# Query copies split between ScalarE and DVE, and two score steps issued ahead of two transposes, in a decoder layer on eight cores

## The chip, the cores and the metric

The kernel runs on all 8 cores of one Trainium2 chip. Each core computes two of the sixteen sequences with its own copy of the program, and the cores don't talk to each other. The time is the device time of the slowest core, in microseconds (us). TensorE is called PE here, VectorE DVE, ScalarE ACT and GpSimd POOL. A change of less than 2% is about what a measurement of this kernel can't tell from none.

## The reference

One decoder layer with three residual blocks, each followed by a layer norm. The part that matters here is the second block, attention of the 64 rows of a sequence over 128 keys (64 context rows and the 64 own rows), with 16 query heads that share 4 key and value heads:

```python
hidden = jnp.concatenate([context, latents], axis=1)
q = (latents @ Wq.T).reshape(b, q_len, H, HD)        # H = 16, HD = 96
k = (hidden @ Wk.T).reshape(b, s_len, KV, HD)        # KV = 4
v = (hidden @ Wv.T).reshape(b, s_len, KV, HD)
scores = jnp.einsum('bkgqd,bksd->bkgqs', q, k) / sqrt(HD)    # q grouped into KV x G, G = 4
attn = softmax(scores)
out = jnp.einsum('bkgqs,bksd->bkgqd', attn, v)
return out.reshape(b, q_len, H * HD) @ Wo.T
```

Ahead of it stands an autocorrelation block (done with Fourier matrices on PE), and behind it a gated feed-forward block with low-rank additions.

## The kernel before

Everything of a core fits on the chip at once: 128 rows (2 sequences of 64), 512 columns, all weights in SBUF. Nothing is looped over tiles; each engine has one written-out list of steps, and semaphores order the engines against one another. A wait stands in the list where it was written, and what is behind it on that engine waits too.

The attention runs over the four key heads v = 0 to 3. For each v the steps are these (the name is that of the helper in the code):

- `queries(v)` on PE: the projection of four query heads, 12 matmuls of 128x128 in f32 (L251), into the PSUM bank `q_b[v % 2]`. A column block m of 128 rows holds head m in its rows 0 to 95, and a third of head 3 in its rows 96 to 127.
- `queries_out(v)` on ACT, for v = 1 to 3: the copies from PSUM to the tile `QC`, scaled by 1/sqrt(96): two pieces of 96 rows (L616) and three pieces of 32 rows (L618), which gather head 3. The semaphore is `q_out`. For v = 0 DVE does it (L811, L812).
- `score(v)` on PE (L354): needs all of `QC`, and for v >= 2 the bank of scores free (`p_normed`); it signals `s_ps`.
- `row_max(v)` on DVE (L819), then `exp_scores(v)` on ACT (L626), then `normalise(v)` on DVE (a reciprocal L824 and a product L827 into `PX`, signalled by `p_normed`).
- `turn_probs(v)` on PE (L363): four transposes of `PX`; then `probs_out(v)` on DVE (L834) copies them to `PT`; then `attend(v)` on PE (L372).
- `heads_hi(v)` and `heads_lo(v)` on DVE (L848, L850; L857, L859): the upper and lower parts of the heads' output, in f32r, each one piece of 96 rows and three pieces of 32 rows.
- `project_out(v, m)` and `finish_out(3)` on PE (L377): the output projection in three passes. The last passes wait for `ot_lo`, which `heads_lo(3)` signals, and behind them DVE folds the result into the rows (L886) and the feed-forward block begins.

ACT also rounds the weights of the output projection, one set for each v (`round_out`, L608), and POOL works out their lower parts from that (L712). The DVE list after the last query copy of v = 0 is: `row_max(0)`, `normalise(0)`, `probs_out(0)`, `row_max(1)`, `normalise(1)`, `heads_hi(0)`, `row_max(2)`, `probs_out(1)`, `heads_lo(0)`, `normalise(2)`, `heads_hi(1)`, `row_max(3)`, `probs_out(2)`, `heads_lo(1)`, `normalise(3)`, `heads_hi(2)`, `probs_out(3)`, `heads_lo(2)`, `heads_hi(3)`, `heads_lo(3)`.

Of the kernel before, what the change touches and what calls it, by code (L numbers as in the profile page):

```python
# [10 lines left out]
ALU = mybir.AluOpType  # L11
ACT = mybir.ActivationFunctionType
AX = mybir.AxisListType

P = 128
CORES = 8
B, S, D = 16, 64, 512
BC = B // CORES
ROWS = BC * S
KD = D // P  # L20
H, KV, HD = 16, 4, 96
G = H // KV
CH = G * HD // P
HPC = P - HD
# [9 lines left out]
SCALE = float(np.float32(1.0) / np.sqrt(np.float32(HD)))  # L34
# [45 lines left out]
def decoder_layer(nc, xT, ctxT, wkT, wvT, wqT, woT, w13, w2T, a13, b13, a2, fwd_even, fwd_odd, inv_even, inv_odd, consts, out):  # L80
    ctx = ExitStack()
    with ctx:
        def sb(name, shape, dt=F32):
            return ctx.enter_context(nc.sbuf_tensor(name, [P] + shape, dt))
# [4 lines left out]
        def sem(name):  # L89
            return ctx.enter_context(nc.semaphore(name))  # L90
# [32 lines left out]
        with ExitStack() as front:  # L123
# [20 lines left out]
        QC = sb("QC", [2, BC, G, S])  # L144
# [10 lines left out]
        q_b, s_b, pt_b, pv_b, wo_acc = bk[0:2], [bk[2], bk[5]], bk[3], [bk[6], bk[0], bk[6], bk[1]], [bk[4], bk[7]]  # L155
# [16 lines left out]
        ones_set, diag_done, rstd_ps, x1n_out, x1r_ps, x1r_out = (  # L172
            sem("ones_set"), sem("diag_done"), sem("rstd_ps"), sem("x1n_out"), sem("x1r_ps"), sem("x1r_out"))
        kx_ps, vx_ps, kx_out, vx_out = sem("kx_ps"), sem("vx_ps"), sem("kx_out"), sem("vx_out")
        q_ps, q_out, s_ps, max_ready, exped, p_normed = (
            sem("q_ps"), sem("q_out"), sem("s_ps"), sem("max_ready"), sem("exped"), sem("p_normed"))
        pt_ps, pt_out, pv_ps, ot_hi, ot_lo, wo_ps = sem("pt_ps"), sem("pt_out"), sem("pv_ps"), sem("ot_hi"), sem("ot_lo"), sem("wo_ps")
        wv_hi, wv_lo, x1_hi, x1_lo = sem("wv_hi"), sem("wv_lo"), sem("x1_hi"), sem("x1_lo")
        wo_hi, wo_lo, w13_hi, w13_lo = sem("wo_hi"), sem("wo_lo"), sem("w13_hi"), sem("w13_lo")
# [45 lines left out]
        def _(pe):  # L225
# [19 lines left out]
            def project_t(dst, wts, act, done, chunks=range(CH), pairs_out=None):  # L245

                for m in chunks:
                    for i, k in enumerate((0, 3, 1, 2)):
                        if pairs_out and m == 0 and i % 2 == 0:
                            pe.wait_ge(pairs_out, 1 + i // 2)  # L250
                        ins = pe.matmul(dst[:, m * P:(m + 1) * P], wts[:, k, m * P:(m + 1) * P], act[:, k, :],  # L251
                                        start=i == 0, stop=i == KD - 1)
                if m == CH - 1:
                    ins.then_inc(done, 1)
# [62 lines left out]
            for half in range(2):  # L317
                for im in range(2):
                    ins = pe.matmul(even_b[:, half * ROWS:(half + 1) * ROWS], IT[:, 2 * half + im], PR[:, 0, im, :], start=im == 0, stop=im == 1)  # L319
# [17 lines left out]
            def queries(v):  # L337
                pe.wait_ge(loaded[f"wq{v}"], 16)
                if v >= 2:
                    pe.wait_ge(q_out, v - 1)  # L340
                project_t(q_b[v % 2], WQ[:, v], X1N, q_ps)

            def score(v):
                pe.wait_ge(kc_out, 2)
                pe.wait_ge(kx_out, 1 if v < KV - 1 else 2)
                pe.wait_ge(q_out, v + 1)
                if v == 1:
                    pe.wait_ge(kx_out, 2)
                if v >= 2:
                    pe.wait_ge(p_normed, v - 1)  # L350
                for u in range(4):
                    b, j = divmod(u, 2)
                    q = QC[0:HD, v % 2, b, 2 * j:2 * j + 2, :].rearrange("p a b -> p (a b)")
                    ins = pe.matmul(s_b[v % 2][:, u * P:(u + 1) * P], q, KC[0:HD, v, 2 * b:2 * b + 2].rearrange("p a b -> p (a b)"),  # L354
                                    start=True, stop=True)
                ins.then_inc(s_ps, 1)

            def turn_probs(v):
                pe.wait_ge(p_normed, v + 1)
                if v >= 1:  # L360
                    pe.wait_ge(pt_out, v)
                for u in range(4):
                    ins = pe.transpose(pt_b[:, u * P:(u + 1) * P], PX[:, v % 2, u, :], EYE)  # L363
                ins.then_inc(pt_ps, 1)

            def attend(v):
                pe.wait_ge(pt_out, v + 1)
                pe.wait_ge(kx_out, 2)
                if v == 2:
                    pe.wait_ge(ot_lo, 1)  # L370
                for b in range(BC):
                    ins = pe.matmul(pv_b[v][0:HD, b * 2 * P:(b + 1) * 2 * P], VB[:, b, v * HD:(v + 1) * HD],  # L372
                                    PT[:, v % 2, 2 * b:2 * b + 2, :].rearrange("p a b -> p (a b)"), start=True, stop=True)
                ins.then_inc(pv_ps, 1)
# [43 lines left out]
            for k in range(KD):  # L418
                ins = pe.transpose(x1r_b[:, k * P:(k + 1) * P], X1N[:, k, :], EYE)
# [9 lines left out]
            turn_probs(0)  # L429
            score(1)  # L430
            queries(2)
            pe.wait_ge(vx_out, 1)
            attend(0)
            turn_probs(1)
            score(2)
            queries(3)
            attend(1)
            turn_probs(2)
            score(3)
            pe.wait_ge(x1r_out, 1)  # L440
            project_out(0, 0)
            project_out(0, 1)
# [27 lines left out]
            for k in range(KD):  # L470
                ins = pe.transpose(x2_b[:, k * P:(k + 1) * P], XN2[:, k * P:(k + 1) * P], EYE)
# [22 lines left out]
            for k in range(KD):  # L494
                ins = pe.matmul(lora_b[0:LP, 0:ROWS], A13[:, k, :], X2T[:, k, :], start=k == 0, stop=k == KD - 1)  # L495
# [48 lines left out]
        def _(act):  # L544
# [65 lines left out]
            def queries_out(v):  # L610
                act.wait_ge(q_ps, v + 1)
                if v >= 2:
                    act.wait_ge(s_ps, v - 1)
                act_dst = QC[:, v % 2]
                for b in range(BC):
                    act.activation(act_dst[0:HD, b, 0:CH, :], q_b[v % 2][0:HD, 0:CH * P].rearrange("p (m b s) -> p b m s", m=CH, b=BC)[:, b], ACT.Copy, scale=SCALE)  # L616
                for m in range(CH):
                    ins = act.activation(act_dst[HPC * m:HPC * (m + 1), :, CH, :],  # L618
                                         q_b[v % 2][HD:P, m * P:(m + 1) * P].rearrange("p (b s) -> p b s", b=BC), ACT.Copy, scale=SCALE)
                ins.then_inc(q_out, 1)  # L620

            def exp_scores(v):
# [12 lines left out]
            for b in range(BC):  # L635
                ins = act.activation(VB[S * (1 - b):S * (2 - b), b, :], vproj[S * b:S * (b + 1), 0:KV * HD], ACT.Copy)
# [4 lines left out]
            for v in range(1, KV):  # L641
                queries_out(v)
                round_out(v)
                if v == 1:
                    act.wait_ge(vx_ps, 1)
                    for b in range(BC):
                        r = slice(S * b, S * (b + 1))
                        ins = act.activation(VB[r, b, :], vproj[r, 0:KV * HD], ACT.Copy)
# [77 lines left out]
        def _(dve):  # L726
# [10 lines left out]
            def link(ins):  # L737
                mark(ins)
                settle()
# [68 lines left out]
            rb = RB[:].rearrange("p (b s) -> p b s", b=BC)  # L808
            for m in range(CH):
                src = q_b[0][:, m * P:(m + 1) * P].rearrange("p (b s) -> p b s", b=BC)  # L810
                dve.tensor_tensor(QC[0:HD, 0, :, m, :], src[0:HD], rb[0:HD], ALU.mult)  # L811
                ins = dve.tensor_tensor(QC[HPC * m:HPC * (m + 1), 0, :, CH, :], src[HD:P], rb[HD:P], ALU.mult)  # L812
            ins.then_inc(q_out, 1)

            def row_max(v):
                dve.wait_ge(s_ps, v + 1)
                if v >= 2:
                    dve.wait_ge(exped, v - 1)
                dve.tensor_reduce(nb[:, v % 2, :], s_b[v % 2][:].rearrange("p (u k) -> p u k", u=4), AX.X, ALU.max,  # L819
                                  negate=True).then_inc(max_ready, 1)  # L820

            def normalise(v):
                dve.wait_ge(exped, v + 1)
                link(dve.reciprocal(rc[:, v % 2, :], sm[:, v % 2, :]))  # L824
                if v >= 2:
                    dve.wait_ge(pt_ps, v - 1)
                dve.tensor_tensor(PX[:, v % 2], s_b[v % 2][:].rearrange("p (u k) -> p u k", u=4),  # L827
                                  rc[:, v % 2, :].unsqueeze(2).to_broadcast([P, 4, P]), ALU.mult).then_inc(p_normed, 1)

            def probs_out(v):  # L830
                dve.wait_ge(pt_ps, v + 1)
                if v >= 2:
                    dve.wait_ge(pv_ps, v - 1)
                dve.tensor_copy(PT[:, v % 2], pt_b[:].rearrange("p (u r) -> p u r", u=4)).then_inc(pt_out, 1)  # L834
# [18 lines left out]
            def heads_lo(v):  # L853

                dve.wait_ge(ot_hi, v + 1)
                src, hi, lo = heads(v)
                dve.tensor_tensor(lo[0:HD], src[0:HD, 0:CH], hi[0:HD].bitcast(F32), ALU.subtract)  # L857
                for m in range(CH):
                    ins = dve.tensor_tensor(lo[HD:P, m], src[HPC * m:HPC * (m + 1), CH], hi[HD:P, m].bitcast(F32), ALU.subtract)  # L859
                ins.then_inc(ot_lo, 1)  # L860

            row_max(0)
            normalise(0)
            probs_out(0)
            row_max(1)
            normalise(1)
            heads_hi(0)
            row_max(2)
            probs_out(1)
            heads_lo(0)  # L870
            normalise(2)
            heads_hi(1)
            row_max(3)
# [120 lines left out]
```

## Time and profile before

| what | value |
|---|---|
| time, median of 3 runs | 83.11 us (82.42 to 83.65) |
| time of the profiled execution | 83.51 us |
| its span on core 6, the slowest | 81.7 us |
| spans of the other seven cores | 79.0 to 80.1 us |

The span is the time from the first to the last instruction of a core; the time of the execution holds 1.8 us more, which lies around the program. Core 6 is longer than the others by a stretch before the attention begins; the steps from there on stand at the same distances from each other on the other cores. All times in the rows are microseconds from the start of core 6's span.

### The profile page before, as it was taken

The page shows a single profiled execution, that of the slowest core. Times are in us where ns is not written, and L with a number is a line of the kernel's source. Part 1 is how long each engine was busy: PE and PEld are TensorE (multiplying, and loading weights), DVE is VectorE, ACT ScalarE, POOL GpSimd, SP SyncE. Part 2 cuts the span into 40 slices and gives each one's busy share as a digit, 9 for nine tenths or more (in the row PEclk, how much of TensorE's full clock was granted, in tenths as well). Part 3 has the DMA queues.
Part 4 walks back from the last instruction along what each step waited for, and adds up shares of the span by engine and source line. Part 5 has one row for each costly group of instructions (what it writes and reads, how often), then busy time and mean ns, then how long its engine had stood idle before and what let it go on. Part 6 is the DMA issues. An engine that isn't in the chain of part 4 may idle for free.

```text
span 81.7 us, 1311 instructions; the slowest of 8 cores (79.0 to 81.7 us)
## 1 busy us (share of the span) xinstructions
PE 71.6 (88%) x468; PEld 60.5 (74%) x469; DVE 43.2 (53%) x113; ACT 37.9 (46%) x101; POOL 32.9 (40%) x26
## 2 busy tenths in 40 slices
PE   4965999998899999999998999999999999997200
PEld 1254974997798977999987969898985999984000
DVE  1110019839303900341547997999968736792750
ACT  6001063412307359699889679994003237231000
POOL 7700010030719931950970972999940030300020
PEclk9999999999999999999999999999999999999955
DMA  2898999999999999599999820000000000000003
GB/s 15 291 119 257 307 297 316 324 343 310 313 313 334 342 337 352 160 285 283 280 275 369 352 79 5 0 8 0 0 0 0 0 0 0 0 0 0 8 0 128
DMA packets 3858, 13.90 MB, mean 170 GB/s; under 512 B 908, under 2 KB 1548, under 8 KB 3596
## 3 DMA queue, kind: packets, MB, share of 16 engines
q1 hardware_dynamic: 3708, 13.68, 54.8%
q10 hardware_dynamic: 144, 0.13, 0.5%
q8 instruction: 4, 0.07, 0.3%
q14 instruction: 2, 0.02, 0.1%
HBM read 13.42 MB, written 0.26 MB: 167 GB/s over the span
## 4 chain that ended last, share of the span: by engine, by line
PE 64%; issue 12%; DMA 8%; DVE 7%; ACT 2%; POOL 1%; SPq 1%; POOLq 1%; DVEq 0%
PE bank L251 14%; PE bank L377 11%; DMA FT<-in_fwd_odd 8%; PE bank L281 5%; PE bank L354 5%; PE bank L265 3%; PE bank L481 3%; PE bank L259 3%; PE bank L372 2%; PE bank L363 2%; PE bank L235 1%; PE bank L319 1%; PE bank L230 1%; POOL HS L721 1%; PE bank L495 1%
## 5 line engine op out<-in xcount | busy, mean ns | idle before, releaser
L712 POOL TENSOR_TENSOR WOL<-WO,WOH 128x1536 fp32r<-128x1536 f32 x4 | 13.8, 3451 | 10.9 <-ACT WOH L608 10.9
L281 PE MATMUL bank<-BUSY 128*128 128x512 bf16 x23 | 7.7, 493 | 1.3 <-DVE BUSY L755 1.2
L251 PE MATMUL bank<-XT,WQ 128*128 128x128 f32 x72 | 8.5, 275 | 0.0
L251 PEld LDWEIGHTS bank<-XT,WQ 128*128 128x128 f32 x72 | 8.3, 192 | 0.0
L693 POOL TENSOR_TENSOR RSTD<-vh,CONSTS 128x1 f32<-128x1 f32 x3 | 1.7, 556 | 15.1 <-DVE vh L748 12.9
L377 PE MATMUL bank<-WOH,OTH 128*128 128x256 f32 x24 | 6.3, 299 | 0.0
L715 POOL TENSOR_TENSOR W13L<-W,WKVR 128x688 fp32r<-128x688 f32 (+1 forms) x2 | 6.3, 3144 | 0.0
L281 PEld LDWEIGHTS bank<-BUSY 128*128 128x128 bf16 x24 | 2.7, 121 | 4.7 <-issue 2.4
L626 ACT ACTIVATE bank<-bank,nb 128x128 f32<-128x128 f32 x16 | 5.4, 338 | 1.7 <-DVE nb L819 1.7
L608 ACT ACTIVATE WOH<-WO 128x1536 fp32r<-128x1536 f32 x4 | 5.9, 1485 | 0.1
L377 PE MATMUL bank<-WOL,OTH 128*128 128x256 f32 x24 | 5.9, 281 | 0.0
L819 DVE TENSOR_REDUCE nb<-bank 128x4 f32<-128x512 f32 x4 | 2.8, 692 | 5.8 <-PE bank L354 5.8
L377 PE MATMUL bank<-WOH,OTL 128*128 128x256 f32 x24 | 5.3, 284 | 0.0
L354 PE MATMUL bank<-KC,QC 96*128 96x128 f32 x32 | 4.4, 279 | 0.4 <-ACT QC L618 0.3
L377 PEld LDWEIGHTS bank<-WOH,OTH 128*128 128x128 f32 x24 | 4.3, 189 | 0.3 <-issue 0.3
L354 PEld LDWEIGHTS bank<-KC,QC 96*128 96x128 f32 x32 | 3.9, 191 | 0.8 <-issue 0.8
L377 PEld LDWEIGHTS bank<-WOL,OTH 128*128 128x128 f32 x24 | 4.2, 188 | 0.0
L554 ACT ACTIVATE SQ<-bank 128x256 f32<-128x256 f32 x2 | 0.8, 383 | 7.5 <-PE bank L230 4.9
L765 DVE TENSOR_TENSOR CORR<-TE,bank 128x129 f32<-128x129 f32 x1 | 0.3, 291 | 7.5 <-PE bank L298 7.5
L372 PE MATMUL bank<-PT,VB 128*96 128x256 f32 x16 | 4.2, 384 | 0.0
L377 PEld LDWEIGHTS bank<-WOH,OTL 128*128 128x128 f32 x24 | 3.9, 188 | 0.2 <-DVE OTL L859 0.2
L834 DVE COPY PT<-bank 128x512 f32<-128x512 f32 x4 | 2.7, 686 | 2.1 <-PE bank L363 2.0
(177 smaller groups left out, 171.3 us busy)
## 6 DMA issues: line engine op xcount, KB each, us to landing
WQ<-in_wqT SPq DMA_DIRECT2D x4, 768.0 KB, 15.7
WO<-in_woT SPq DMA_DIRECT2D x4, 768.0 KB, 22.6
W<-in_w SPq DMA_DIRECT2D x1, 1376.0 KB, 10.7
A<-in_a SPq DMA_DIRECT2D x1, 1376.0 KB, 11.8
WKV<-in_wkT SPq DMA_DIRECT2D x1, 768.0 KB, 9.5
WKV<-in_wvT SPq DMA_DIRECT2D x1, 768.0 KB, 11.6
W<-in_w2T SPq DMA_DIRECT2D x1, 768.0 KB, 12.8
CONSTS<-in_consts SPq DMA_DIRECT2D x1, 261.0 KB, 6.6
```

The source lines that it names most:

```text
L251: ins = pe.matmul(dst[:, m * P:(m + 1) * P], wts[:, k, m * P:(m + 1) * P], act[:, k, :], start=i == 0, stop=i == KD - 1)
L259: ins = pe.matmul(kproj[:, m * P:(m + 1) * P], WK[:, j, m * P:(m + 1) * P], CTX[:, j, :], start=j == 0, stop=j == KD - 1)
L281: pe.matmul(dst[:], BUSY[:, 0:P], BUSY[:], start=True, stop=True)
L354: ins = pe.matmul(s_b[v % 2][:, u * P:(u + 1) * P], q, KC[0:HD, v, 2 * b:2 * b + 2].rearrange("p a b -> p (a b)"), start=True, stop=True)
L372: ins = pe.matmul(pv_b[v][0:HD, b * 2 * P:(b + 1) * 2 * P], VB[:, b, v * HD:(v + 1) * HD], PT[:, v % 2, 2 * b:2 * b + 2, :].rearrange("p a ...
L377: return pe.matmul(wo_acc[n][:, 0:HALF], heads[:, v % 2, m, :], wts[:, v, m, n * HALF:(n + 1) * HALF], start=start, stop=stop)
L608: act.activation(WOH[:, v], WO[:, v], ACT.Copy).then_inc(wo_hi, 1)
L626: ins = act.activation(s_b[v % 2][:, u * P:(u + 1) * P], s_b[v % 2][:, u * P:(u + 1) * P], ACT.Exp, bias=nb[:, v % 2, u:u + 1], accum_out= ...
L712: pool.tensor_tensor(WOL[:, v], WO[:, v], WOH[:, v].bitcast(F32), ALU.subtract).then_inc(wo_lo, 1)
L715: pool.tensor_tensor(W13L[:, q], W13[:, q], W13H[:, q].bitcast(F32), ALU.subtract).then_inc(w13_lo, 1)
L819: dve.tensor_reduce(nb[:, v % 2, :], s_b[v % 2][:].rearrange("p (u k) -> p u k", u=4), AX.X, ALU.max, negate=True).then_inc(max_ready, 1)
L834: dve.tensor_copy(PT[:, v % 2], pt_b[:].rearrange("p (u r) -> p u r", u=4)).then_inc(pt_out, 1)
```

## The change

The three 32-row pieces of the query copies of v = 1, 2 and 3 leave ACT and become three DVE instructions each, in a new helper `queries_rest(v)` with a semaphore of its own, `q_rest`. The score steps wait for both semaphores, and so do the projections that write the bank again. On DVE the new helper stands behind `normalise(0)` for v = 1, behind `row_max(1)` for v = 2, and behind `heads_lo(0)` for v = 3. For v = 0 DVE now does its three 96-row pieces first. On PE `score(2)` changes places with `turn_probs(1)`, and `score(3)` with `turn_probs(2)`.

```diff
             def score(v):
                 pe.wait_ge(q_out, v + 1)
+                pe.wait_ge(q_rest, v + 1)
...
             attend(0)
+            score(2)
             turn_probs(1)
-            score(2)
             queries(3)
             attend(1)
+            score(3)
             turn_probs(2)
-            score(3)
             pe.wait_ge(x1r_out, 1)
...
                 for b in range(BC):
-                    act.activation(act_dst[0:HD, b, 0:CH, :], ..., ACT.Copy, scale=SCALE)
-                for m in range(CH):
-                    ins = act.activation(act_dst[HPC * m:HPC * (m + 1), :, CH, :], ..., ACT.Copy, scale=SCALE)
+                    ins = act.activation(act_dst[0:HD, b, 0:CH, :], ..., ACT.Copy, scale=SCALE)
                 ins.then_inc(q_out, 1)
...
+            def queries_rest(v):
+
+                dve.wait_ge(q_ps, v + 1)
+                if v >= 2:
+                    dve.wait_ge(s_ps, v - 1)
+                for m in range(CH):
+                    src = q_b[v % 2][:, m * P:(m + 1) * P].rearrange("p (b s) -> p b s", b=BC)
+                    ins = dve.tensor_scalar(QC[HPC * m:HPC * (m + 1), v % 2, :, CH, :], src[HD:P], SCALE, None, ALU.mult)
+                ins.then_inc(q_rest, 1)
...
             row_max(0)
             normalise(0)
+            queries_rest(1)
             probs_out(0)
             row_max(1)
+            queries_rest(2)
             normalise(1)
             heads_hi(0)
             row_max(2)
             probs_out(1)
             heads_lo(0)
+            queries_rest(3)
             normalise(2)
```

On DVE, between `row_max(1)` and `row_max(3)`, the list of the kernel before reads as follows. `nb` is written by the row maximum, `rc` and `PX` by `normalise`, `OTH` by `heads_hi`, `PT` by `probs_out`, `OTL` by `heads_lo`.

```order
L819 TENSOR_REDUCE nb<-bank 128x4 [waits s_ps]
L824 RECIPROCAL rc<-sm 128x4 [waits exped]
L827 TENSOR_TENSOR PX<-bank,rc 128x512 [waits dve_chain]
L848 CAST OTH<-bank 96x384 [waits pv_ps]
L850 CAST OTH<-bank 32x128 x3
L819 TENSOR_REDUCE nb<-bank 128x4 [waits exped,s_ps]
L834 COPY PT<-bank 128x512 [waits pt_ps]
L857 TENSOR_TENSOR OTL<-bank,OTH 96x384 [waits ot_hi]
L859 TENSOR_TENSOR OTL<-bank,OTH 32x128 x3
L824 RECIPROCAL rc<-sm 128x4 [waits exped]
```

The same stretch of DVE in the changed kernel, whose line numbers are higher by 12 here:

```order
L831 TENSOR_REDUCE nb<-bank 128x4 [waits s_ps]
L824 TENSOR_SCALAR QC<-bank 32x2x64 [waits s_ps,q_ps]
L824 TENSOR_SCALAR QC<-bank 32x2x64 x2
L836 RECIPROCAL rc<-sm 128x4 [waits exped]
L839 TENSOR_TENSOR PX<-bank,rc 128x512 [waits dve_chain]
L860 CAST OTH<-bank 96x384 [waits pv_ps]
L862 CAST OTH<-bank 32x128 x3
L831 TENSOR_REDUCE nb<-bank 128x4 [waits exped,s_ps]
L846 COPY PT<-bank 128x512 [waits pt_ps]
L869 TENSOR_TENSOR OTL<-bank,OTH 96x384 [waits ot_hi]
L871 TENSOR_TENSOR OTL<-bank,OTH 32x128 x3
L824 TENSOR_SCALAR QC<-bank 32x2x64 [waits s_ps,q_ps]
```

Three `QC` pieces now stand between the row maximum and the reciprocal of `normalise(1)`, and three more between `heads_lo(0)` and `normalise(2)`.

On PE, from the end of `attend(0)` to the begin of `queries(3)`, before:

```order
L372 MATMUL bank<-PT,VB 96x256
L363 MATMUL bank<-CONSTS,PX 128x128 [waits pt_out,p_normed]
L363 MATMUL bank<-CONSTS,PX 128x128 x3
L354 MATMUL bank<-KC,QC 128x128 [waits q_out,p_normed,kx_out,kc_out]
L354 MATMUL bank<-KC,QC 128x128 x3
L251 MATMUL bank<-XT,WQ 128x128 [waits q_out,in_wq3]
```

And in the changed kernel:

```order
L374 MATMUL bank<-PT,VB 96x256
L356 MATMUL bank<-KC,QC 128x128 [waits q_rest,q_out,p_normed,kx_out,kc_out]
L356 MATMUL bank<-KC,QC 128x128 x3
L365 MATMUL bank<-CONSTS,PX 128x128 [waits pt_out,p_normed]
L365 MATMUL bank<-CONSTS,PX 128x128 x3
L251 MATMUL bank<-XT,WQ 128x128 [waits q_rest,q_out,in_wq3]
```

The score step with its waits now stands ahead of the four transposes of `PX`; the same exchange is made once more behind `attend(1)`.

## Rows read from the trace of the kernel before

**Rows 1.** The page, first part: busy time of each engine.

```profile
PE 71.6 (88%) x468; PEld 60.5 (74%) x469; DVE 43.2 (53%) x113; ACT 37.9 (46%) x101; POOL 32.9 (40%) x26
```

**Rows 2.** Chain of waits, around the second score: start us, us, what.

```profile
43.20 0.28 ACT QC L618
43.48 0.25 issue
...
44.90 0.69 DVE nb L819
```

**Rows 3.** DVE in order of time: start us, us, operation, idle before and releaser.

```profile
35.78 0.69 DVE L827 TENSOR_TENSOR PX<-bank,rc 128x512 f32<-128x512 f32 x1
38.51 0.69 DVE L834 COPY PT<-bank 128x512 f32<-128x512 f32 x1 [2.04 <-PE bank L363]
...
41.77 0.18 DVE L824 RECIPROCAL rc<-sm 128x4 f32<-128x4 f32 x1 [1.67 <-ACT bank L626]
...
42.95 0.55 DVE L848 CAST OTH<-bank 96x384 fp32r<-96x384 f32 x1 [0.28 <-PE bank L372]
43.52 0.89 DVE L850 CAST OTH<-bank 32x128 fp32r<-32x128 f32 x3
44.90 0.69 DVE L819 TENSOR_REDUCE nb<-bank 128x4 f32<-128x512 f32 x1 [0.49 <-PE bank L354]
45.50 0.68 DVE L834 COPY PT<-bank 128x512 f32<-128x512 f32 x1
46.10 0.54 DVE L857 TENSOR_TENSOR OTL<-bank,OTH 96x384 fp32r<-96x384 f32 x1
46.66 0.89 DVE L859 TENSOR_TENSOR OTL<-bank,OTH 32x128 fp32r<-32x128 f32 x3
47.58 0.18 DVE L824 RECIPROCAL rc<-sm 128x4 f32<-128x4 f32 x1
47.79 0.69 DVE L827 TENSOR_TENSOR PX<-bank,rc 128x512 f32<-128x512 f32 x1
48.44 0.55 DVE L848 CAST OTH<-bank 96x384 fp32r<-96x384 f32 x1
...
50.39 0.69 DVE L819 TENSOR_REDUCE nb<-bank 128x4 f32<-128x512 f32 x1 [0.49 <-PE bank L354]
...
59.51 0.89 DVE L859 TENSOR_TENSOR OTL<-bank,OTH 32x128 fp32r<-32x128 f32 x3
```

**Rows 4.** PE in order of time: transposes, scores, queries, last projection passes.

```profile
37.88 0.60 PE L363 MATMUL bank<-CONSTS,PX 128*128 128x128 f32 x4
38.31 1.06 PE L354 MATMUL bank<-KC,QC 96*128 96x128 f32 x8
...
42.75 0.64 PE L363 MATMUL bank<-CONSTS,PX 128*128 128x128 f32 x4
43.73 1.13 PE L354 MATMUL bank<-KC,QC 96*128 96x128 f32 x8 [0.34 <-ACT QC L618]
44.70 2.84 PE L251 MATMUL bank<-XT,WQ 128*128 128x128 f32 x24
47.38 1.03 PE L372 MATMUL bank<-PT,VB 128*96 128x256 f32 x4
...
60.45 0.62 PE L377 MATMUL bank<-WOH,OTL 128*128 128x256 f32 x3
```

**Rows 5.** ACT in order of time: the two 96-row copies of v = 2.

```profile
42.09 0.54 ACT L616 ACTIVATE QC<-bank 96x192 f32<-96x192 f32 x2 [0.35 <-PE bank L251]
```

**Rows 6.** The tile QC: duration ns min/median/max, first and last start.

```profile
L618 ACT ACTIVATE QC<-bank x9: 269/271/273, 36.5 to 48.7; 32x128 f32<-32x128 f32 x9
...
L812 DVE TENSOR_TENSOR QC<-bank,RB x3: 291/293/296, 27.2 to 28.4; 32x128 f32<-32x128 f32 x3
```

**Rows 7.** Two stretches: busy us (count) of PE, PEld, DVE, ACT, POOL; clock.

```profile
45.00:50.00 5.00, 4.84 (x38) 4.10 (x38) 4.75 (x12) 3.87 (x14) 3.44 (x1) 1.00 0.43 178
...
75.00:81.70 6.70, 1.10 (x4) 0.68 (x4) 2.70 (x8) 0.00 (x0) 0.55 (x1) 0.72 0.13 42
```

More of the change, by code:

```diff
@@ L174, in decoder_layer @@
         kx_ps, vx_ps, kx_out, vx_out = sem("kx_ps"), sem("vx_ps"), sem("kx_out"), sem("vx_out")
-        q_ps, q_out, s_ps, max_ready, exped, p_normed = (
-            sem("q_ps"), sem("q_out"), sem("s_ps"), sem("max_ready"), sem("exped"), sem("p_normed"))
+        q_ps, q_out, q_rest, s_ps, max_ready, exped, p_normed = (
+            sem("q_ps"), sem("q_out"), sem("q_rest"), sem("s_ps"), sem("max_ready"), sem("exped"), sem("p_normed"))
         pt_ps, pt_out, pv_ps, ot_hi, ot_lo, wo_ps = sem("pt_ps"), sem("pt_out"), sem("pv_ps"), sem("ot_hi"), sem("ot_lo"), sem("wo_ps")
@@ L340, in queries @@
                     pe.wait_ge(q_out, v - 1)
+                    pe.wait_ge(q_rest, v - 1)
                 project_t(q_b[v % 2], WQ[:, v], X1N, q_ps)
@@ L615, in queries_out @@
                 for b in range(BC):
-                    act.activation(act_dst[0:HD, b, 0:CH, :], q_b[v % 2][0:HD, 0:CH * P].rearrange("p (m b s) -> p b m s", m=CH, b=BC)[:, b], ACT.Copy, scale=SCALE)
-                for m in range(CH):
-                    ins = act.activation(act_dst[HPC * m:HPC * (m + 1), :, CH, :],
-                                         q_b[v % 2][HD:P, m * P:(m + 1) * P].rearrange("p (b s) -> p b s", b=BC), ACT.Copy, scale=SCALE)
+                    ins = act.activation(act_dst[0:HD, b, 0:CH, :], q_b[v % 2][0:HD, 0:CH * P].rearrange("p (m b s) -> p b m s", m=CH, b=BC)[:, b], ACT.Copy, scale=SCALE)
                 ins.then_inc(q_out, 1)
@@ L810, in _ @@
                 src = q_b[0][:, m * P:(m + 1) * P].rearrange("p (b s) -> p b s", b=BC)
-                dve.tensor_tensor(QC[0:HD, 0, :, m, :], src[0:HD], rb[0:HD], ALU.mult)
+                ins = dve.tensor_tensor(QC[0:HD, 0, :, m, :], src[0:HD], rb[0:HD], ALU.mult)
+            ins.then_inc(q_out, 1)
+            for m in range(CH):
+                src = q_b[0][:, m * P:(m + 1) * P].rearrange("p (b s) -> p b s", b=BC)
                 ins = dve.tensor_tensor(QC[HPC * m:HPC * (m + 1), 0, :, CH, :], src[HD:P], rb[HD:P], ALU.mult)
-            ins.then_inc(q_out, 1)
+            ins.then_inc(q_rest, 1)
[3 more added lines that the diff above has]
+                    dve.wait_ge(s_ps, v - 1)
+                for m in range(CH):
+                    src = q_b[v % 2][:, m * P:(m + 1) * P].rearrange("p (b s) -> p b s", b=BC)
+                    ins = dve.tensor_scalar(QC[HPC * m:HPC * (m + 1), v % 2, :, CH, :], src[HD:P], SCALE, None, ALU.mult)
+                ins.then_inc(q_rest, 1)
             def row_max(v):
```

## The prediction, made before the changed kernel ran

> **What bounds the kernel now.** I read the page first. PE is busy 71.6 of 81.7 us and DVE only 43.2 [rows 1], which invites the reading that PE is the bound and DVE has room. That is an average over the whole span, so the next view is the chain of waits around the steps that the change touches. There the score of v = 2 (L354, which starts at 43.73 [rows 4]) is released by the last 32-row copy of ACT, which ends at 43.48, with 0.25 us of issue between; and from that score the chain doesn't go on along PE but to DVE's row maximum at 44.90 [rows 2].
>
> So I read DVE in order of time [rows 3]. A row without a bracket started without any idle time before it. From the row maximum at 44.90 on there is one bracket alone, the 0.49 us ahead of the row maximum at 50.39; from 50.39 to the end of the last lower part (59.51 + 0.89 = 60.40) DVE never waits. The last passes of the output projection on PE start at 60.45 [rows 4], 0.05 us behind that end. Hence in the 15 us from 44.90 on, the end is set by a DVE list that is full but for 0.49 us, though DVE is at 53% over the span. PE's matmuls look dense beside it only because the two lists are nearly of one length.
>
> **The change, part by part.** *ACT loses three copies for each v.* Each takes 0.271 us [rows 6], three with their gaps some 0.83, nine in all. ACT's end counted ahead of the score of v = 2. Elsewhere the step behind the copies that anyone is waiting for is the exponentials, and those wait for DVE's row maximum, so the time that ACT saves is worth nothing by itself.
>
> *DVE gets three instructions for each v.* The nearest rows are DVE's own: three 32x128 pieces out of PSUM take 0.89 us, and the next one starts 0.92 after the first (46.66 to 47.58) [rows 3]; the query pieces of v = 0 took 0.293 each [rows 6]. I take 0.92 for a group of three. The lower bound is another pair of rows: the copy at 45.50 starts 0.60 after a row maximum that is 0.69 long, so neighbours can overlap by 0.09. If every piece did, a group would cost 0.92 - 3 x 0.09 = 0.65. The upper bound is taken below, as a rival.
>
> The three pieces are written to partitions 0, 32 and 64, and read from 96. The rows of `OTL` and `OTH`, whose start partitions alternate in the same way, show no overlap: 0.30 from piece to piece. The Trainium skill ("VectorE: DVE Perf Modes", section "Two Vector instructions with no wait between them") says that an instruction is held until all earlier ones are finished when its input or its output starts in another group of 32 partitions than the last one did. By that rule the groups cost 0.92, and not 0.65; the trace agrees.
>
> *The first group, v = 1, is free.* It follows the product that ends at 36.47, and DVE idles for 2.04 us before the copy at 38.51 [rows 3]. 0.92 fits in. If that cover were gone it would be 0.92 more.
>
> *The second group, v = 2, stands ahead of `normalise(1)`.* It needs the projection of v = 2, whose end releases ACT at 42.09 [rows 5], so DVE starts it there and not at 41.77, where the reciprocal started [rows 3]. Behind it are queued, without a wait that isn't already met: `normalise(1)` and `heads_hi(0)` (its input was there at 42.95), and then `row_max(2)`. By the distances of rows 3: group 0.92 (to 43.01), reciprocal 0.21 and product 0.65 (47.58 to 48.44; to 43.87), `heads_hi` 1.48 (0.57 from 42.95 to 43.52, and 0.91; to 45.35). `row_max(2)` starts at 45.35 and not at 44.90: **0.45 late**.
>
> *PE in the meantime.* With the pieces on DVE the score of v = 2 can start at 42.09 + 0.89 + 0.05 = 43.03, and not at 43.73. It then takes 0.97 to the next step (43.73 to 44.70 [rows 4]), up to 44.00, and the transposes wait for the product (ready at 43.91, so for nothing). They take 0.43 until the next step (37.88 to 38.31 [rows 4]), and `queries(3)` starts at about 44.45 and not at 44.70: PE gains 0.25 us. That is what the exchange of the steps hides: the product is 1.2 us later than before, and costs PE nothing here. `row_max(2)` has its score at about 44.2, long before 45.35. The gain of PE doesn't reach DVE.
>
> *The third group, v = 3, stands in the full list.* From `row_max(2)` at 45.35: row maximum 0.60, copy 0.60, `heads_lo(0)` 0.56 + 0.92 (to 48.03), the group 0.92 (to 48.95; its input, the projection that now ends near 47.3, is there), `normalise(2)` 0.86 (to 49.81), `heads_hi(1)` 1.48 (to 51.29). `row_max(3)` starts at **51.29, and not at 50.39**. As a sum: 0.45 late, + 0.92 for the group, - 0.49, as the idle time ahead of `row_max(3)` is used up, is 0.88; with the rounding of the steps 0.90. The exponentials between come 0.45 later and are still done before `normalise(2)`, which comes 1.37 later.
>
> *The score of v = 3 on PE* now waits for the third group: `attend(1)` starts 0.25 earlier than 47.38 [rows 4] and is through by 48.15, the pieces are done at 48.92. PE stands for 0.8 us, and `score(3)` is done by 50.1, which is 1.2 before `row_max(3)` is ready for it. The transposes behind it end at about 50.4, and the output projection of v = 0 starts 0.25 later than before. It has slack there: nothing behind it is wanted by DVE before 54.8.
>
> *Behind 50.39* DVE's list is unchanged and has no idle time to absorb anything, so all of it moves by 0.90: the last lower part ends at 61.30, and the last passes of PE, the fold and the feed-forward block follow at their old distances. ACT's and POOL's weight roundings come earlier by the pieces saved and have their room. Sum: **+0.90 us** on core 6. The profiled execution of 83.51 would be 84.4; the median, 0.40 below it, goes from 83.11 to **84.0**.
>
> **The rivals.** *PE is the bound after all.* For it: PE's 88%, and the gap before the score of v = 2, which the change closes. It would hold if DVE's row maxima were not next in the chain. Then only PE's gain counts: 0.25 us at `queries(3)`, at most the 0.55 that PE stands before the score (43.73 - 42.75 - 0.43 [rows 4]). That gives 82.9, or 82.6 at the best. Against it: rows 2 and 3. Chance 0.08.
>
> *The pieces overlap as other neighbours do.* Two groups at 0.65: row maximum 2 is 0.18 late, and the sum is 0.90 - 2 x 0.27 = 0.36, or 83.5. Against it are the unoverlapped pieces of rows 3. Chance 0.08.
>
> *Two engines at one bank.* ACT's 96-row copies and DVE's pieces now read the same PSUM bank from 42.09 on. If one had to stand aside, DVE's group would start behind ACT's 0.54 us [rows 5], and again partly for v = 3: 0.90 + 0.54 = 1.44, or 84.6. They read different partitions, 0 to 95 and 96 to 127. The Trainium skill ("PSUM — Partial Sum Buffer", section "PSUM bank collisions raise a hardware error") has it that accesses to one bank in different groups of 32 partitions may happen at the same time. By that rule this rival costs nothing; no row here shows it. Chance 0.09.
>
> *The other side: slower by more than 2%.* The one mechanism is PE's clock. PE will stand 0.8 us before `score(3)`, where it was busy 4.84 of 5 us [rows 7]. The clock was 1.00 there; it fell only where PE had run dry at the end, 0.72 over the last stretch [rows 7]. If it fell to the lower level, half of the full one, in the new gap and stayed there for the next 4 us of the full PE list, these would take 4 us more. By the times above PE leads DVE by 1.2 us at `row_max(3)`, which would hide as much: 84.0 + 2.8 = 86.8. It decides once PE loses more than that 1.2 us. The waits of this kernel inside the attention are all short and left the clock at 1.00, so I give it 0.04.
>
> The order of both kernels shows that the pieces do move and that the scores do change places, so "the change does nothing" isn't a case.
>
> **How the numbers follow.** The DVE list carries 0.71, for 84.0; its bounds are +0.7 to +1.1, from 0.86 to 0.95 for a group and a start 0.1 either way. The other cases give 82.9, 83.5, 84.6 and 86.8. The range takes in the first of them only at its edge, and the spread of medians of such a kernel, some half a microsecond (the three runs before lie between 82.42 and 83.65): 83.0 to 84.9. 2% is 1.7 us: slower than 84.8 needs the clock, or the bank with a bad spread, 0.07; faster than 81.4 has no case but chance, 0.02; within 2% has the rest, 0.91.
>
> **What would show it.** In the profile after: DVE without idle from about 42.1 to 61.3 on core 6's scale, the row maximum of v = 3 0.9 us later against `queries(2)`' end than now; the group of three at 0.92; the score of v = 2 released by DVE and about 0.7 earlier; `queries(3)` 0.25 earlier; a new PE wait of 0.8 us for `QC` ahead of the score of v = 3; and the last passes 0.05 behind the last lower part, still. It is wrong if brackets stand in DVE's list between 45 and 61, if the pieces take less than 0.25 each, or if PE's last passes wait for something else than `OTL`.

## The result, and the profile after

The changed kernel is slower by 0.9%: a median of 83.70 us (83.20 to 84.66, 22 runs) beside 83.29 us for the kernel before in the same session (22 runs). The ratio is 1.009, with a 95% interval of 1.006 to 1.012, which is 0.5 to 1.0 us. The ratios and intervals, here and below, are taken over the executions in the faster of the two states in which a program on eight cores runs, so 1.009 isn't the ratio of the two medians, which is 1.005. The prediction had +0.9 us and 84.0. Its range, 83.0 to 84.9, holds 83.70, but it holds the 83.29 of the kernel before too, so a median inside it says little by itself: the weight lies on the interval of the ratio and on the traces.

The page of the profiled execution, first part. It is again core 6 whose rows are shown.

```profile
span 80.8 us, 1315 instructions; the slowest of 8 cores (80.3 to 80.9 us)
...
PE 68.8 (85%) x469; PEld 57.9 (72%) x469; DVE 45.7 (57%) x122; ACT 35.2 (44%) x92; POOL 32.9 (41%) x26
```

Its span is shorter than the 81.7 of before, though the kernel is slower. That is the stretch ahead of the attention, which differs from one execution to the next and from core to core: two profiles must be laid over each other at a common event. I use the start of `attend(0)`, since PE comes to it through an unbroken list in both: 41.88 before and 40.11 after, so that 1.77 is to be added to the rows below to compare them with [rows 3, 4].

DVE in order of time, the rows that answer to [rows 3]:

```profile
34.01 0.69 DVE L839 TENSOR_TENSOR PX<-bank,rc 128x512 f32<-128x512 f32 x1
34.73 0.91 DVE L824 TENSOR_SCALAR QC<-bank 32x128 f32<-32x128 f32 x3
36.74 0.69 DVE L846 COPY PT<-bank 128x512 f32<-128x512 f32 x1 [1.10 <-PE bank L365]
...
40.31 0.91 DVE L824 TENSOR_SCALAR QC<-bank 32x128 f32<-32x128 f32 x3 [1.99 <-PE bank L251]
41.25 0.18 DVE L836 RECIPROCAL rc<-sm 128x4 f32<-128x4 f32 x1
41.46 0.69 DVE L839 TENSOR_TENSOR PX<-bank,rc 128x512 f32<-128x512 f32 x1
42.07 0.55 DVE L860 CAST OTH<-bank 96x384 fp32r<-96x384 f32 x1
42.63 0.89 DVE L862 CAST OTH<-bank 32x128 fp32r<-32x128 f32 x3
43.55 0.69 DVE L831 TENSOR_REDUCE nb<-bank 128x4 f32<-128x512 f32 x1
...
46.23 0.91 DVE L824 TENSOR_SCALAR QC<-bank 32x128 f32<-32x128 f32 x3
47.16 0.18 DVE L836 RECIPROCAL rc<-sm 128x4 f32<-128x4 f32 x1
...
49.46 0.69 DVE L831 TENSOR_REDUCE nb<-bank 128x4 f32<-128x512 f32 x1
...
58.58 0.89 DVE L871 TENSOR_TENSOR OTL<-bank,OTH 32x128 fp32r<-32x128 f32 x3
```

There is no bracket from 41.25 to the last lower part: the list has no idle time left, where before it had 0.49 us ahead of each of two row maxima. `row_max(2)` is at 43.55 + 1.77 = 45.32, 0.42 later than 44.90. `row_max(3)` is at 51.23, 0.84 later than 50.39; and the last lower part is 0.84 later as well. Nothing behind absorbs it.

PE in order of time, the rows that answer to [rows 4]:

```profile
40.11 1.03 PE L374 MATMUL bank<-PT,VB 128*96 128x256 f32 x4
41.48 1.13 PE L356 MATMUL bank<-KC,QC 96*128 96x128 f32 x8 [0.34 <-DVE QC L824]
42.44 0.61 PE L365 MATMUL bank<-CONSTS,PX 128*128 128x128 f32 x4
42.89 2.84 PE L251 MATMUL bank<-XT,WQ 128*128 128x128 f32 x24
45.56 1.03 PE L374 MATMUL bank<-PT,VB 128*96 128x256 f32 x4
47.39 1.13 PE L356 MATMUL bank<-KC,QC 96*128 96x128 f32 x8 [0.80 <-DVE QC L824]
...
59.53 0.62 PE L379 MATMUL bank<-WOH,OTL 128*128 128x256 f32 x3
```

The new wait of 0.80 us stands ahead of the score of v = 3, as forecast. The last passes start 0.06 behind the end of the last lower part (58.58 + 0.89 = 59.47). The chain of waits has in the attention DVE's pieces and reciprocal, where before the second score was released by ACT [rows 2]:

```profile
46.84 0.30 DVE QC L824
47.13 0.03 issue
47.16 0.19 DVE rc L836
...
59.53 1.33 PE bank L379 x9
```

**A measure that is finer than the device time.** From the start of `attend(0)` to the start of the last passes it is 60.45 - 41.88 = 18.57 us before and 59.53 - 40.11 = 19.42 us after, on core 6. I read the same two starts on all eight cores: 18.56 to 18.58 before, 19.40 to 19.42 after. The stretch holds all that was changed apart from v = 1, and it differs by 0.02 between cores, where the spans of the cores in the profile of before lie between 79.0 and 81.7. I call it the attention stretch. It says +0.85 us.

### The profile page after: what moved, and what is told of

Its sections match the earlier page's. It is cut to its first block, busy times and chain, and to the rows that moved or that the text cites. A ratio compares the mean times of both kernels' runs of the same rounds, so it can differ in the third digit from the quotient of the medians.

```text
span 80.8 us, 1315 instructions; the slowest of 8 cores (80.3 to 80.9 us)
## 1 busy us (share of the span) xinstructions
PE 68.8 (85%) x469; PEld 57.9 (72%) x469; DVE 45.7 (57%) x122; ACT 35.2 (44%) x92; POOL 32.9 (41%) x26
## 4 chain that ended last, share of the span: by engine, by line
PE 49%; DVE 19%; issue 15%; DMA 8%; SPq 2%; POOL 1%; POOLq 1%; ACT 1%; DVEq 1%
PE bank L251 14%; PE bank L379 9%; DMA CONSTS<-in_consts 8%; PE bank L265 3%; PE bank L483 3%; PE bank L356 2%; DVE QC L824 2%; PE bank L281 2%; DVE OTH L862 2%; DVE OTL L871 2%; DVE PT L846 2%; SPq L194 2%; PE bank L319 1%; PE bank L374 1%; DVE OTH L860 1%
## 5 line engine op out<-in xcount | busy, mean ns | idle before, releaser
L281 PE MATMUL bank<-BUSY 128*128 128x512 bf16 x24 | 7.2, 453 | 1.2 <-DVE BUSY L754 1.2
L824 DVE TENSOR_SCALAR QC<-bank 32x128 f32<-32x128 f32 x9 | 2.6, 294 | 2.1 <-PE bank L251 2.0
L251 PE MATMUL bank<-X1T,WQ 128*128 128x128 f32 x24 | 3.3, 281 | 0.3 <-DVE X1T L797 0.3
L658 ACT ACTIVATE XN<-ROWSB,m 128x512 f32<-128x512 f32 x1 | 0.7, 723 | 6.6 <-DVE m L905 6.6
```

The costliest lines, as they stand in the source:

```text
L281: pe.matmul(dst[:], BUSY[:, 0:P], BUSY[:], start=True, stop=True)
L824: ins = dve.tensor_scalar(QC[HPC * m:HPC * (m + 1), v % 2, :, CH, :], src[HD:P], SCALE, None, ALU.mult)
```

## The experiments

All ratios are to the kernel before, run on the same chip in the same session, with 95% intervals. The attention stretch is that of the profiled execution; its eight cores agree to 0.02 us, but for 0.05 us in swap_only and probs_act, 0.09 us in probs_act_base, and v3_twice.

| kernel | ratio | interval | attention stretch, us |
|---|---|---|---|
| before | 1 | | 18.57 |
| the change | 1.009 | 1.006 to 1.012 | 19.42 |
| pieces_only | 1.0136 | 1.0082 to 1.0191 | 19.92 |
| swap_only | 1.0027 | 0.9993 to 1.0062 | 19.01 |
| v3_on_act | 0.9995 | 0.9954 to 1.0036 | 18.54 |
| v3_twice | 1.0256 | 1.0199 to 1.0313 | 20.34 or 20.92 |
| v1_twice | 1.0129 | 1.0078 to 1.0180 | 19.41 |
| wait_last | 1.0062 | 1.0023 to 1.0100 | 19.40 |
| probs_act | 0.9952 | 0.9906 to 0.9997 | 18.10 |
| probs_act_base | 0.9927 | 0.9890 to 0.9964 | 18.26 |
| probs_act_waits | 0.9931 | 0.9885 to 0.9977 | 17.99 |
| base_waits | 0.9914 | 0.9880 to 0.9947 | 18.15 |

Against the 2% of the first section, all of these kernels count as the same as the kernel before except v3_twice, where the interval reaches from 2.0 to 3.1% and the verdict stays open. The narrower intervals and the stretch are what the readings below rest on.

### The two halves of the change

The theory was that the DVE list is the bound, the rival that PE is. The first two kernels do one half of the change each.

```diff
# pieces_only, against the change
             attend(0)
-            score(2)
             turn_probs(1)
+            score(2)
             queries(3)
             attend(1)
-            score(3)
             turn_probs(2)
+            score(3)
```

> The changed kernel with both scores back behind the transposes, as in the kernel before; the 32-row pieces stay on DVE. Theory (the DVE list is the bound): score of v = 2 now waits behind a product that is 1.2 us late, queries(3) starts 0.65 us later than before, and DVE gets idle time again ahead of row_max(2) and row_max(3). Sum by the distances of the trace of before: row_max(3) 1.2 us late, so 1.2 us slower than before (ratio 1.014) and 0.35 slower than the change. Rival (PE is the bound): the same 0.65 at queries(3) and nothing more, ratio 1.008.

Measured: 1.0136, and 1.35 us in the attention stretch (1.2 expected). The exchange of the steps is therefore worth 0.50 us once the pieces are on DVE (19.92 against 19.42). DVE of this kernel, core 1, shows idle time ahead of the row maxima again, 0.28 us, and PE stands for a product. The first fence is DVE, the second PE; the product that ends at 42.64 is the one that PE waits for at 42.70:

```profile
41.95 0.69 DVE L839 TENSOR_TENSOR PX<-bank,rc 128x512 f32<-128x512 f32 x1
...
44.29 0.69 DVE L831 TENSOR_REDUCE nb<-bank 128x4 f32<-128x512 f32 x1 [0.28 <-PE bank L356]
```

```profile
42.70 0.66 PE L365 MATMUL bank<-CONSTS,PX 128*128 128x128 f32 x4 [1.07 <-DVE PX L839]
...
48.87 0.66 PE L365 MATMUL bank<-CONSTS,PX 128*128 128x128 f32 x4 [1.08 <-DVE PX L839]
```

The rival's 1.008 lies just outside the interval, and the trace is at 1.35 and not 0.65.

```diff
# swap_only, against the kernel before
             attend(0)
-            turn_probs(1)
             score(2)
+            turn_probs(1)
             queries(3)
             attend(1)
-            turn_probs(2)
             score(3)
+            turn_probs(2)
```

> The kernel before with only the two scores moved ahead of the transposes; the 32-row pieces stay on ACT. Theory: the score of v = 2 starts as before (43.73, released by ACT) and the transposes behind it come 0.4 later, so queries(3) starts 0.43 later, and the same again at v = 3. PE falls 0.8 us behind at attend(3) while DVE falls 0.4 behind: PE is then the bound, +0.6 us, ratio 1.007. Rival (the exchange is what costs in the change, the pieces are free): +0.9, ratio 1.010 or more.

Measured: 1.0027 and 0.44 us, less than the 0.6 I had. `row_max(2)` is on time and `row_max(3)` 0.44 late, about as worked out. PE isn't the bound at the end: its last passes start 0.06 behind the last lower part (58.55 + 0.89 = 59.44; 59.50). I had let PE fall behind by all it lost at the two scores, and forgotten that it had short waits of its own between the projection passes, which took up the rest. But up to `row_max(3)` it is PE that counts here: nothing is added to DVE's list, it still has 0.49 us of idle time ahead of either row maximum, and the 0.44 by which the score of v = 3 comes later on PE reaches the end in full. Neither half is a gain alone, and the exchange loses where ACT does the pieces, since PE then stands 0.82 us for them twice:

```profile
42.34 1.13 PE L354 MATMUL bank<-KC,QC 96*128 96x128 f32 x8 [0.82 <-ACT QC L618]
...
48.27 1.13 PE L354 MATMUL bank<-KC,QC 96*128 96x128 f32 x8 [0.82 <-ACT QC L618]
```

### One group at a time

```diff
# v3_on_act, against the change
                 ins.then_inc(q_out, 1)
+                if v == KV - 1:
+                    for m in range(CH):
+                        ins = act.activation(act_dst[HPC * m:HPC * (m + 1), :, CH, :], ..., ACT.Copy, scale=SCALE)
+                    ins.then_inc(q_rest, 1)
...
             heads_lo(0)
-            queries_rest(3)
             normalise(2)
```

> The changed kernel, but the three pieces of v = 3 are done by ACT again behind its two 96-row copies (signalled by q_rest); the pieces of v = 1 and 2 stay on DVE and both scores stay ahead. Theory: the group of 0.92 in the full part of the DVE list is what costs; row_max(2) is 0.43 late and that is absorbed by the 0.49 of idle time ahead of row_max(3). row_max(3) is on time within 0.05, PE 0.1 late: ratio 1.001 to the kernel before, 0.8 us faster than the change. Rival (what costs is the delayed normalise(1) or the exchange at v = 3, not the group): stays at about 1.008.

Measured: 0.9995 and 18.54, 0.03 less than before. This is the experiment that places the loss. With one group of three instructions taken out of DVE's list, all of the 0.85 is gone, while the delayed `normalise(1)` and both exchanges are still there. The row maxima show it, core 0:

```profile
44.13 0.69 DVE L836 TENSOR_REDUCE nb<-bank 128x4 f32<-128x512 f32 x1
...
49.16 0.69 DVE L836 TENSOR_REDUCE nb<-bank 128x4 f32<-128x512 f32 x1
```

They are 5.03 apart; in the change 49.46 - 43.55 = 5.91, and before 5.49 with 0.49 of idle time in it [rows 3].

```diff
# v3_twice, against the change (XTRA is a spare tile)
             def queries_rest(v):
...
+                if v == 3:
+                    for m in range(CH):
+                        src = q_b[v % 2][:, m * P:(m + 1) * P].rearrange("p (b s) -> p b s", b=BC)
+                        dve.tensor_scalar(XTRA[HPC * m:HPC * (m + 1), m], src[HD:P], SCALE, None, ALU.mult)
```

> The changed kernel, with three more DVE pieces of the same kind ahead of those of v = 3, written to a spare tile. Theory: 0.92 more in the full part of the DVE list, all of it on the path: ratio 1.020 to the kernel before, 1.8 us slower, and PE waits 1.7 us for QC ahead of the score of v = 3. Rival (PE is the bound, or the DVE list has slack): less than half of it, ratio under 1.015.

Measured: 1.0256, more than expected, though the interval just holds the 1.020, and there are two answers in one execution. On cores 1, 3, 6 and 7 the attention stretch is 20.34 or 20.35, 0.92 to 0.93 more than in the change: the length of the group, to the hundredth. On cores 0, 2, 4 and 5 it is 20.91 to 20.93, another 0.58. Core 4, in three stretches; the columns are busy time and count of PE, PEld, DVE, ACT and POOL, then the granted clock:

```profile
46.00:49.30 3.30, 1.57 (x11) 1.15 (x10) 3.14 (x10) 2.37 (x4) 1.52 (x1) 1.00 0.53 133
49.80:53.00 3.20, 3.20 (x18) 3.20 (x17) 3.11 (x8) 1.86 (x9) 3.05 (x2) 0.51 0.00 0
54.00:55.00 1.00, 1.00 (x9) 0.92 (x9) 0.53 (x1) 0.98 (x2) 0.47 (x1) 1.00 0.06 16
```

And PE of the same core: the wait ahead of the score is now 1.73 us, and the passes behind it start 0.21 apart, where they start 0.12 apart in the stretch after (54.62 to 54.74). The last fence is DVE of this core:

```profile
48.34 1.13 PE L357 MATMUL bank<-KC,QC 96*128 96x128 f32 x8 [1.73 <-DVE QC L829]
...
50.27 0.41 PE L380 MATMUL bank<-WOH,OTH 128*128 128x256 f32 x1
50.49 0.41 PE L380 MATMUL bank<-WOL,OTH 128*128 128x256 f32 x1
...
54.62 0.28 PE L380 MATMUL bank<-WOH,OTH 128*128 128x256 f32 x1
54.74 0.28 PE L380 MATMUL bank<-WOL,OTH 128*128 128x256 f32 x1
```

```profile
54.47 0.55 DVE L865 CAST OTH<-bank 96x384 fp32r<-96x384 f32 x1 [0.47 <-PE bank L375]
```

This is the clock rival, at twice the gap. Behind the wait of 1.73 us PE worked from 48.34 on, at first still at 2.4 GHz (the stretch up to 49.30 has 1.00), and then the clock fell to 1.2 GHz. PE came to `attend(2)` 13.28 us behind `attend(0)` on this core, and 11.73 us behind it on core 1, which kept its clock: 1.55 us lost, of which about 1.0 was hidden, and DVE's `heads_hi(2)` waited 0.47 us for the rest. The other four cores had the same wait of 1.73 us and kept the clock at 1.00; what decides between them is not shown. In the change itself, with a wait of 0.80 us, the clock was 1.00 on every core from 40 to 75 us.

The Trainium skill ("TensorE: Matmul & The Clock Gate", "Part 1: The HAM clock gate (the "warmup" mystery)") gives the gate two states in its table, half rate when idle and full rate when busy. By that the granted clock should read 0.50 where it has fallen and 1.00 elsewhere; the trace agrees, with 1.00 in two of the rows above and 0.51 in the one between, whose first 0.1 us lie ahead of the fall.

```diff
# v1_twice, against the change
+                if v == 1:
+                    for m in range(CH):
+                        src = q_b[v % 2][:, m * P:(m + 1) * P].rearrange("p (b s) -> p b s", b=BC)
+                        dve.tensor_scalar(XTRA[HPC * m:HPC * (m + 1), m], src[HD:P], SCALE, None, ALU.mult)
```

> The changed kernel, with three more DVE pieces of the same kind ahead of those of v = 1, written to a spare tile. Theory: they fall into DVE's idle time ahead of probs_out(0), 1.10 us in the profile of the change, and cost nothing: ratio 1.008 to 1.009 as the change. Rival (any added DVE work costs by its length): 1.020, as with the pieces doubled at v = 3.

Measured: 1.0129, between the two, and the interval holds both 1.009 and 1.018. The trace settles it. The attention stretch is unchanged at 19.41, but ahead of it, from the product with the ones (L413 in the kernel before) to `attend(0)`, all cores have 16.91 to 16.92 us, where those of all the other kernels have 16.55 to 16.60: 0.35 us. I had named the wrong cover. The pieces of v = 1 aren't wanted by `probs_out(0)` but by the score of v = 1, which comes 0.2 us before. Core 6:

```profile
36.46 0.91 DVE L829 TENSOR_SCALAR QC<-bank 32x128 f32<-32x128 f32 x3
37.55 0.69 DVE L851 COPY PT<-bank 128x512 f32<-128x512 f32 x1 [0.19 <-PE bank L366]
```

```profile
36.92 0.60 PE L366 MATMUL bank<-CONSTS,PX 128*128 128x128 f32 x4
37.62 1.13 PE L357 MATMUL bank<-KC,QC 96*128 96x128 f32 x8
```

The doubled pieces end at 37.37, and the score starts 0.25 later, at 37.62, instead of 0.43 behind the transposes at 37.35. That is 0.27 of the 0.35 us; the rest is that the score, behind a wait, takes 0.97 us to the next step and not 0.90. In the change the single group ends at 35.64 and the score starts at 36.53, so there it is free, as measured: 16.56 to 16.59.

### The handover to the score

In the change the score of v = 2 starts 0.26 us behind the end of the pieces (40.31 + 0.91 = 41.22; 41.48), and for v = 3 it is 0.25. I had taken 0.05.

```diff
# wait_last, against the change
                 pe.wait_ge(q_out, v + 1)
-                pe.wait_ge(q_rest, v + 1)
                 if v == 1:
                     pe.wait_ge(kx_out, 2)
                 if v >= 2:
                     pe.wait_ge(p_normed, v - 1)
+                pe.wait_ge(q_rest, v + 1)
```

> The changed kernel, with the wait for q_rest moved behind all the other waits of the score step. In the profile of the change the score starts 0.26 us behind the end of the last piece, though the transposes start 0.05 behind theirs. If the waits written behind the late one cost that, the score of v = 2 and 3 starts 0.2 us earlier behind its piece and queries(3) too; otherwise 0.26 stays. By the theory that DVE's list is the bound the time is that of the change either way, ratio 1.008 to 1.009; if PE were the bound it would be 0.2 to 0.4 us less.

Core 6, DVE's pieces of v = 2 and the two scores:

```profile
40.86 0.91 DVE L824 TENSOR_SCALAR QC<-bank 32x128 f32<-32x128 f32 x3 [1.99 <-PE bank L251]
```

```profile
41.91 1.13 PE L356 MATMUL bank<-KC,QC 96*128 96x128 f32 x8 [0.23 <-DVE QC L824]
...
47.82 1.13 PE L356 MATMUL bank<-KC,QC 96*128 96x128 f32 x8 [0.80 <-DVE QC L824]
```

The score now starts 0.14 behind the pieces (41.77 to 41.91) and no longer 0.26. In this step a single wait written behind the one that comes last, and met long before, cost 0.12 us. That is no price of every such wait, for the transposes have one too:

```python
            def turn_probs(v):
                pe.wait_ge(p_normed, v + 1)
                if v >= 1:
                    pe.wait_ge(pt_out, v)
```

In pieces_only the wait for `p_normed` is the one that comes last, the one for `pt_out` stands behind it, and still they start 0.06 us behind the product (42.64 to 42.70). What sets the two steps apart, and with it the other 0.09 us of the score, stays open. The attention stretch is 19.40, as before, since DVE is the bound. The ratio of 1.0062 is lower than that of the change, but the intervals overlap and the stretch doesn't move, so I take it for the same.

### Giving DVE room

In the change ACT stands for DVE's row maxima ahead of the exponentials: 1.08 us for v = 1, 2.05 for v = 2 and 1.84 for v = 3. The copies of the turned probabilities, 0.60 in DVE's list, fit there.

```diff
# probs_act, against the change; probs_act_base is the same, against the kernel before
+            def probs_out(v):
+                act.wait_ge(pt_ps, v + 1)
+                if v >= 2:
+                    act.wait_ge(pv_ps, v - 1)
+                act.activation(PT[:, v % 2], pt_b[:].rearrange("p (u r) -> p u r", u=4), ACT.Copy).then_inc(pt_out, 1)
...
+                if v > 1:
+                    probs_out(v - 1)
                 exp_scores(v)
             act.activation(W13H[:, 1:], W13[:, 1:], ACT.Copy).then_inc(w13_hi, 1)
+            probs_out(KV - 1)
...
-            probs_out(1)
-            probs_out(2)
-            probs_out(3)
```

> The changed kernel, and in it the copies of the turned probabilities of v = 1, 2 and 3 (probs_out) go from DVE to ACT, where each stands ahead of exp_scores(v + 1), and the last one behind the rounding of the feed-forward weights. Theory: with 0.60 less for each of the three in the DVE list, DVE is no longer the bound and the 0.92 of the pieces of v = 3 is paid for; PE, which lost nothing at v = 2 and stands less ahead of the score of v = 3, sets the end, about 0.45 us earlier than in the kernel before: ratio 0.9945, 1.2 us faster than the change. Rival (the handover through ACT and its queue cost as much as they save): ratio 1.00 or above.

> The kernel before, with the same move of probs_out(1 to 3) from DVE to ACT and nothing of the change. ACT then has its own three query pieces for each v ahead of them. Theory: DVE's list is 1.8 us shorter and PE becomes the bound; PE gains only its own short waits, 0.3 us: ratio 0.996. If it equals probs_act, the pieces on DVE bring nothing even with DVE relieved; if probs_act is faster by 0.2 us or more, the change pays once DVE has room.

Measured: 0.9952 and 0.9927, both faster than the kernel before beyond their intervals, the first only just (its interval ends at 0.9997); in the attention stretch 0.47 and 0.31 us less. In the first of them PE's last passes are no longer held up: those with the lower parts follow 0.35 behind those before them, without a wait. DVE's last lower part ends at 57.91 + 0.89 = 58.80, 0.07 before them, so the two engines are level there, and that PE alone is the bound is not shown. Core 7:

```profile
58.52 0.52 PE L379 MATMUL bank<-WOH,OTH 128*128 128x256 f32 x3
58.87 0.60 PE L379 MATMUL bank<-WOH,OTL 128*128 128x256 f32 x3
```

And the wait for `QC` ahead of the score of v = 3 is down from 0.80 to 0.34 us.

The last two kernels put the late wait last in the score step as well, `q_rest` in probs_act and `q_out` in probs_act_base, by the same edit as in wait_last.

> The changed kernel with probs_out(1 to 3) on ACT, and the wait for q_rest written last in the score step. There PE is the bound (its last passes followed one another without a wait), and the order of the waits gave 0.12 us for each of the two scores in the changed kernel. Theory: this now counts, 0.24 us, from 18.10 to 17.86 between attend(0) and the last passes, 0.7 us less than in the kernel before: ratio 0.991 to 0.992. Rival (DVE is next and takes over): 0.995 as without it.

> The kernel before with probs_out(1 to 3) on ACT and the wait for q_out written last in the score step, nothing else. Theory: PE and DVE are level there (18.26 us between attend(0) and the last passes), and the row maxima wait for the scores, so both gain the 0.12 of each of the two scores: 18.02, ratio 0.990 to 0.993. It tells, beside the other run, whether the pieces on DVE are worth anything once DVE has room: if the other is not more than 0.2 us faster, they are not.

Measured: 0.9931 and 0.9914; in the attention stretch another 0.11 less in each, 17.99 and 18.15. I had expected 0.24, twice 0.12. In probs_act_waits PE does come to `attend(2)` 0.24 us earlier than in probs_act (10.11 and 10.35 us behind `attend(0)`, core 0), but the lower parts that the pass behind it needs come from DVE only 0.12 earlier: DVE takes over halfway, and the forecast of PE as the bound was wrong. By the stretch, the pieces on DVE and the exchange are worth 0.16 us once DVE has room (0.16 in either pair). That is below the 0.2 us that the expectations set as the mark, so by it they are not worth having. The device times can't tell the pairs apart: their intervals overlap widely, with the medians in the other order. Both versions are faster than the kernel before and the changed kernel.

## Why the prediction was right, and where it wasn't

**What bounds the kernel** was read rightly for the changed kernel: its DVE list, and not PE with its 88%. v3_on_act and v3_twice show it from both sides, -0.88 and +0.92 us for three DVE instructions of 0.92 in all. For the kernel before the reading was too strong. There DVE sets the end only from `row_max(3)` on; ahead of it the row maxima wait for scores, and swap_only, which changes PE's order alone, is 0.44 us longer. Taking 1.8 us out of its DVE list (probs_act_base) gained 0.31. PE was nearly level with DVE, as the prediction says of the two lists.

**The cost of a group** was 0.92 by the rows of `OTL`. It is 0.93 to 0.94 (40.31 to 41.25, 46.23 to 47.16). The pieces did not overlap, as the rows of `OTL` had it, and the second rival is out. **The first group** was free, but I gave the wrong cover: its room ended at the score of v = 1 and not at the copy of 38.51, 0.2 us later. **The second group**: `row_max(2)` forecast 0.45 late, measured 0.42. **The third**: `row_max(3)` forecast 0.90 late, measured 0.84. The forecast had the cast of the heads 0.65 behind the product, in `normalise(1)` and again in `normalise(2)`; it follows by 0.61 and 0.60, which is most of the difference. The 0.65 was no distance of DVE's own: at 48.44 the cast had waited for `attend(1)`, which ends at 47.38 + 1.03 = 48.41 [rows 4]. So a row without a bracket can still hold a short wait, and "without any idle time" was said too strictly.

**PE in the meantime** was the step that missed. I had `queries(3)` 0.25 us earlier; against `attend(0)` it is 42.89 - 40.11 = 2.78 after and 44.70 - 41.88 = 2.82 before, so 0.04 earlier. The cause is the handover: I put the 0.25 between ACT's last copy and the score [rows 2] down to ACT, and gave DVE the 0.05 of the transposes. It belongs to the score step, whoever releases it: 0.25 behind ACT, 0.26 behind DVE, and half of it goes with the order of its waits. That the miss cost nothing in the sum is due to DVE being the bound. Had PE been it, the sum would have been off by 0.2 us. That the new wait ahead of the score of v = 3 came out at the 0.8 us forecast is luck: PE came to it 0.2 us later than forecast, and left it 0.2 us later by the same handover.

**The bank rival** is out: ACT's two 96-row copies beside DVE's pieces take 0.55 us (0.54 before [rows 5]) and the pieces 0.293 each, exactly what DVE's 32-row pieces took with the bank to themselves [rows 6]. **The clock rival** didn't occur in the change, but its mechanism is real: with the wait twice as long, four cores of eight fell to the lower clock in the profiled execution. What I got wrong is its size, 0.58 us there and not 2.8: PE lost 1.55 us at the lower clock and not 4, and the clock was back at 1.00 before `attend(2)`. **The rival with PE as the bound** would have made the changed kernel faster; it is out by the result, and by pieces_only and v3_twice.

The **size** came out at 0.85 us in the trace and 0.5 to 1.0 in the device time, against 0.90. The median of 83.70 is 0.3 us below the 84.0 of the forecast.

## What to carry to other kernels

Before an instruction is moved to an engine with a low busy share, read that engine's rows in order of time and look for the brackets. What counts is the idle time left in the list between the place where the instruction goes in and the next result that another engine waits for; here 0.49 us of it met a group of 0.93 that came on top of a delay of 0.42. An instruction is better brought to an engine that waits for the one you relieve: with the copies of the turned probabilities moved from DVE to ACT, which was standing for DVE's row maxima, the attention stretch was 0.3 to 0.5 us shorter than in the kernel before, while the query pieces moved from ACT to DVE made it 0.85 longer. And compare two profiles by the distance between two events inside the program, which agreed to 0.02 us on eight cores whose spans lay 2.7 us apart.

## What the runs showed of the hardware that I had not expected

- The order in which a PE step's waits are written can count: the score started 0.26 us behind the release with the wait for `p_normed` written after that for `q_rest`, and 0.14 with it before. It doesn't count everywhere: the transposes of pieces_only start 0.06 us behind the product with a wait written behind the late one.
- Behind a PE wait of 1.73 us, and some work at full clock, the granted clock fell to the lower level, 1.2 GHz, on four cores of eight (one profiled execution of v3_twice); behind waits of 0.80 us in the change and 1.08 us in pieces_only it stayed at 1.00 on all.
- ACT and DVE read the same PSUM bank at the same time, in partitions 0 to 95 and 96 to 127, with no loss that shows: 0.55 us for ACT's two copies, against 0.54 alone, and 0.293 us for a piece of DVE's, against 0.293 alone. The Trainium skill ("PSUM — Partial Sum Buffer", "PSUM bank collisions raise a hardware error") says that accesses in different groups of 32 partitions may go on at once; by that nothing was to be expected, and the trace agrees.
